# Wide attention on one core: the next pair's products moved behind the probability transpositions

## The chip, the cores and the metric

The kernel runs on one core of a Trainium2 chip. Its time is the device time of one execution in microseconds; the number that counts is the median of several runs. The engines of a core work side by side, each through its own list of instructions in order, and wait for one another by semaphores: TensorE (PE: matmuls and transpositions), VectorE (DVE), ScalarE (ACT), GpSimd (POOL) and SyncE (SP, which issues transfers).

## The reference, cut to what matters

A decoder of two layers on x of 4 x 256 x 128. The part that the change touches is the first two blocks, attention with 16 heads of 64, first of x on itself, then across to a context of 256 tokens:

```python
# self part: x -> layernorm(x + attention(x))
q, k, v = x @ Wq + bq, x @ Wk + bk, x @ Wv + bv          # 16 heads of 64
x = layernorm(x + softmax(q k^T / sqrt(64)) v @ Wo + bo)
# cross part: x -> layernorm(x + cross(x, ctx))
q, (k, v) = l2norm(ln(x) @ Wq) * q_scale, split(ln(ctx) @ Wkv)
k, v = concat(l2norm(k) * k_scale, null_k), concat(v, null_v)
x = layernorm(x + ln(softmax(8 * q k^T) v @ Wo))
```

Behind it come a narrow attention (heads of 8) with a mixture of experts, and a second layer (attention over each token's own rows, a gated product with the context, and a feed-forward net). The change leaves those as they are.

## The kernel before

All is float32. The wide attention is one loop of steps, the variable `s`, written out for each engine in its own block, and the order in which an engine's block is written is the order in which it works. A pair is two heads of one batch; the 4 batches have 8 pairs each in the self part (pairs 0 to 31) and in the cross part (32 to 63). The work on a pair is spread over steps: in step `s` TensorE makes, in this order,

- the scores of pair s-1 (L1086), into two of the four PSUM banks of `ring`;
- the pair s (`pair(s)`, L1052 to L1069): in the self part the products for queries (L1062) and keys (L1063), in the cross part two transpositions of keys (L1068), into the PSUM bank `misc`. Steps 0 to 2 make their pair ahead of the scores;
- the transposition of pair s-3's probabilities (L1101), into the two halves of `ptb`;
- a V product (L1112);
- the extras of the step: a K or Q product of the cross part into a `ring` bank (L1123, L1131; steps 20 to 51 have one each), and a user of `misc`: a quarter of an output projection (L1148), or transpositions and sums for the cross part (L1140, L1156, L1160, L1165, L1171, L1177);
- the weighted sum of pair s-4 (L1189).

The bank `misc` has one owner at a time. Whoever writes it first waits on `misc_free` for as many releases as it had owners before (`misc_bank`), in the order pair s, extra of step s, pair s+1. A pair is released by ScalarE when it has copied it out (in the self part two copies, L739 and L740; in the cross part one, L742), an extra by VectorE or ScalarE (L720 copies the null weights).

ScalarE's step is: copies of the V product and of the weighted sums (L704, L711 or L713), the pair's copies, the exponentials of pair s-1 (L755, with L752 ahead in the cross part), and copies of the K or Q product. VectorE's step is: copies of the transposed probabilities out of `ptb` (L1501), what it takes from `misc`, the reciprocal of the sums (L1519, in the cross part behind an addition, L1517), the row minima of the new scores (L1528, L1533), the normalisation of pair s-2's probabilities (L1545), and extras such as the statistics of the context in step 5 (L209).

The waits of TensorE around the change are these: the scores wait for the copies of their pair; the transpositions wait until the probabilities are normalised (`norm_done`) and until VectorE has emptied the half of `ptb` (`pt_free`); the V product waits for `o_free`, which ScalarE gives.

Of the kernel before, what the change touches and what calls it, by code (L numbers as in the profile page):

```python
# [92 lines left out]
def decoder(nc, t):  # L93
    ctx = ExitStack()
    with ctx:
# [130 lines left out]
        NP = 2 * B * PAIRS  # L226
# [215 lines left out]
        for piece in "".join(PIECES).split():  # L442
            kind, at = piece.split(":")
            n, _, k = at.partition(".")
            ORDER.append((kind, int(n), int(k or 0)))
# [65 lines left out]
        with nc.Block() as block:  # L511
# [282 lines left out]
            def _(pe):  # L794
# [6 lines left out]
                def misc_bank(key):  # L801
                    if misc_at[key]:
                        pe.wait_ge(misc_free, misc_at[key])
# [248 lines left out]
                def pair(s):  # L1052
                    bb, q = s // PAIRS, s % PAIRS
                    misc_bank(("pair", s))
                    if s == 2:
                        pe.wait_ge(loadW["A_wq"], 16)
                        pe.wait_ge(loadW["A_wk"], 16)
                    if s == PAIRS - 4:
                        pe.wait_ge(loadX, 16)
                    if bb < B:  # L1060
                        xb = xTa[:, bb * S:(bb + 1) * S]
                        nc.tensor.matmul(misc[:, 0:S], A_wq[:, q * P:(q + 1) * P], xb, start=True, stop=True)  # L1062
                        ins = nc.tensor.matmul(misc[:, S:2 * S], A_wk[:, q * P:(q + 1) * P], xb, start=True, stop=True)  # L1063
                    else:
                        if q == 0:
                            pe.wait_ge(khat_ready, 4 * (bb - B + 1))
                        for c in range(CB):
                            ins = nc.tensor.transpose(misc[:, c * P:(c + 1) * P], ktok[(bb - B) % 3][:, c, q * P:(q + 1) * P], ident[:, :])  # L1068
                    ins.then_inc(misc_done, 1)  # L1069

                for s in range(STEPS):
# [6 lines left out]
                    if 1 <= s <= NP:  # L1078
# [5 lines left out]
                        for c in range(CB):  # L1084
                            for h, rows_h in enumerate((slice(0, A), slice(A, P))):
                                ins = nc.tensor.matmul(banks[h][:, c * S:(c + 1) * S], qs[rows_h, c * P:(c + 1) * P], kT[g % 2][rows_h, :],  # L1086
                                                       start=True, stop=True)
                                if c == CB - 1:
                                    ins.then_inc(ring_done, 1)
                    if 3 <= s < NP:  # L1090
                        pair(s)
                    if TL <= s < NP + TL:
                        g = s - TL
                        pe.wait_ge(norm_done, g + 1)
                        if g == 0:
                            pe.wait_ge(cst, 2)
                        for c in range(CB):
                            if g >= 1:
                                pe.wait_ge(pt_free, CB * (g - 1) + c + 1)
                            for k in range(4):  # L1100
                                ins = nc.tensor.transpose(ptb[:, c, k * P:(k + 1) * P],  # L1101
                                                          probs[g % 4][:, c, k // 2, (k % 2) * P:(k % 2 + 1) * P], ident[:, :])
                            ins.then_inc(pt_done, 1)
                    if 1 <= s <= NP + TL and s >= 2:
                        pe.wait_ge(o_free, s - 1)
                    if s in v_at:
# [755 lines left out]
```

## Time and profile before

| | |
|---|---|
| median of 3 runs | 635.63 us (635.15 to 637.28) |
| the profiled execution | 636.51 us, of which the span is 634.70 |
| TensorE busy | 581.1 us (92%), 4102 matmul records |
| VectorE, ScalarE, GpSimd busy | 451.9 (71%), 398.4 (63%), 199.2 us (31%) |
| granted TensorE clock, mean | 0.978 of full |

The self part runs from about 9 to 171 us, the cross part to about 339, the rest to 634.7. PE in a profile row is a matmul, PEld its weight load, which can run beside an earlier matmul. A float32 matmul shows as two records. The end of a matmul is modelled, so starts are the surer numbers.

### The profile page before, as it was taken

To read this page: it belongs to the slowest core of one execution; us is meant where nothing else is said; L and a number is where in the kernel's file an instruction comes from. 1 tells how busy PE (TensorE), PEld (TensorE's weight loads), DVE (VectorE), ACT (ScalarE), POOL (GpSimd) and SP (SyncE) were. 2 spreads that over 40 slices of the span, in tenths; PEclk is the share of its full clock that TensorE was granted. 3 is DMA by queue.
4 is the path that set the end of the run, shared out by engine and by line. 5 is a ranking of instruction groups with operands and counts; after the bars stand their busy time and mean duration, and the time that the engine had idled before them with its cause. 6 is when DMAs were issued, how large, how long until landed. Compare 5 with 4: busy or idle time off the path is not lost.

```text
span 634.7 us, 12175 instructions
## 1 busy us (share of the span) xinstructions
PE 581.1 (92%) x4102; PEld 415.1 (65%) x4102; DVE 451.9 (71%) x1341; ACT 398.4 (63%) x1236; POOL 199.2 (31%) x265
## 2 busy tenths in 40 slices
PE   7999999999999999999898799887788995999996
PEld 6676776776776766767666566565688884445543
DVE  2989787776898988999989577879333465783402
ACT  4776667777778787777666467666566771434420
POOL 1243030131442343353504523242167443111101
PEclk9999999999999999999999899999799998899998
DMA  9400990000000000000000000194443820000000
GB/s 283 140 2 22 275 58 1 1 1 2 2 1 2 1 1 2 1 1 2 1 2 2 1 2 2 46 398 154 143 189 89 296 80 21 30 0 2 17 1 18
DMA packets 39662, 36.33 MB, mean 57 GB/s; under 512 B 12496, under 2 KB 34640, under 8 KB 39216
## 3 DMA queue, kind: packets, MB, share of 16 engines
q1 hardware_dynamic: 37840, 32.33, 18.6%
q0 software_dynamic: 1472, 3.05, 1.4%
q8 instruction: 34, 0.56, 0.4%
q14 instruction: 28, 0.23, 0.1%
q10 hardware_dynamic: 288, 0.16, 0.1%
HBM read 26.39 MB, written 9.14 MB: 56 GB/s over the span
## 4 chain that ended last, share of the span: by engine, by line
PE 64%; DVE 23%; ACT 8%; issue 3%; DMA 1%; POOL 1%; POOLq 0%; DVEq 0%; ACTq 0%; SPq 0%
PE ring L1035 9%; PE ring L1086 7%; PE obank L1189 7%; PE ptb L1101 6%; DVE arena L1528 4%; ACT arena L755 3%; PE ptb L1017 3%; DVE arena L1545 3%; PE misc L1148 3%; PE ring L1005 3%; PE obank L1112 3%; PE misc L1062 3%; PE misc L1063 2%; DVE arena L1350 2%; DVE arena L1501 2%
## 5 line engine op out<-in xcount | busy, mean ns | idle before, releaser
L755 ACT ACTIVATE arena<-ring,arena 128x256 f32<-128x256 f32 x256 | 128.9, 518 | 4.5 <-DVE arena L1528 4.4
L1528 DVE TENSOR_REDUCE arena<-ring 128x4 f32<-128x1024 f32 x56 | 68.2, 1218 | 36.0 <-PE ring L1086 35.7
L1501 DVE COPY arena<-ptb 128x512 f32<-128x512 f32 x128 | 81.8, 679 | 3.0 <-PE ptb L1101 2.9
L1545 DVE TENSOR_SCALAR arena<-arena 128x256 f32<-128x256 f32 x256 | 83.4, 370 | 0.0
L1086 PE MATMUL ring<-arena 64*128 64x256 f32 x512 | 72.6, 402 | 0.1
L1189 PE MATMUL obank<-arena 128*64 128x256 f32 x512 | 70.1, 395 | 0.0
L1101 PE MATMUL ptb<-ident,arena 128*128 128x128 f32 x512 | 67.3, 275 | 1.3 <-DVE arena L1545 1.3
L1101 PEld LDWEIGHTS ptb<-ident,arena 128*128 128x128 f32 x512 | 59.1, 142 | 5.4 <-DVE arena L1545 1.7
L1086 PEld LDWEIGHTS ring<-arena 64*128 64x128 f32 x512 | 44.1, 186 | 27.4 <-issue 21.8
L1035 PE MATMUL ring<-arena 128*128 128x512 f32 x128 | 55.8, 592 | 0.0
L294 POOL TENSOR_TENSOR arena<-arena,const 128x2 f32<-128x2 f32 x20 | 3.8, 191 | 158.7 <-DVE arena L1221 158.7
L755 ACT ACTIVATION_READ_ACCUMULATOR arena<-ring,arena 128x1 f32 x256 | 52.9, 207 | 0.0
L1189 PEld LDWEIGHTS obank<-arena 128*64 128x64 f32 x512 | 31.3, 137 | 22.5 <-issue 7.3
L1035 PEld LDWEIGHTS ring<-arena 128*128 128x128 f32 x128 | 24.2, 190 | 29.2 <-issue 28.2
L688 ACT ACTIVATE arena<-ring,arena 128x128 f32<-128x128 f32 x120 | 34.3, 371 | 10.0 <-PE ring L1005 10.0
L1112 PE MATMUL obank<-arena 128*128 128x256 f32 x128 | 38.9, 386 | 1.6 <-ACT arena L704 1.0
L739 ACT ACTIVATE arena<-misc,cols 128x256 f32<-128x256 f32 x32 | 15.2, 475 | 39.4 <-PE misc L1063 39.4
L1733 POOL DMA_INDIRECT yt<-arena x30 | 29.6, 988 | 30.3 <-DVE arena L1449 27.0
L1148 PEld LDWEIGHTS misc<-arena 128*128 128x128 f32 x256 | 33.3, 192 | 4.9 <-issue 3.8
L1766 POOL TENSOR_TENSOR arena<-arena,const 128x32 f32<-128x32 f32 x4 | 21.7, 5427 | 45.4 <-DVE arena L1493 45.4
L698 ACT ACTIVATE arena<-ring,cols 128x512 f32<-128x512 f32 x16 | 11.0, 687 | 39.7 <-PE ring L1035 39.7
L1148 PE MATMUL misc<-arena 128*128 128x128 f32 x256 | 33.7, 275 | 0.0
(293 smaller groups left out, 1236.7 us busy)
## 6 DMA issues: line engine op xcount, KB each, us to landing
arena<-in_M_pack_dram SPq DMA_DIRECT2D x22, 578.0 KB, 6.9
xs<-zero SPq DMA_DIRECT2D x2, 2640.0 KB, 17.1
arena<-in_F_h_dram SPq DMA_DIRECT2D x2, 1024.0 KB, 12.0
arena<-xs SPq DMA_DIRECT2D x2, 528.0 KB, 4.7
arena<-in_B_wkv_dram SPq DMA_DIRECT2D x1, 1024.0 KB, 10.1
arena<-yt SPq DMA_DIRECT2D x2, 512.0 KB
arena<-xs SPq DMA_DIRECT2D x14, 66.0 KB, 5.8
arena<-in_F_w_dram SPq DMA_DIRECT2D x3, 256.0 KB, 12.7
```

What stands on the lines that cost most here:

```text
L688: ins = nc.scalar.activation(mid[u % 3][:, hc, :], ring[:, u % 3, hc * P:(hc + 1) * P], ACT.Gelu, bias=b1[:, hc:hc + 1])
L755: ins = nc.scalar.activation(probs[g % 4][:, c, h, :], ring[:, ring_at["S", g, h] % RING, c * S:(c + 1) * S], ACT.Exp, bias=negmax[:, i, q ...
L1035: ins = nc.tensor.matmul(bank, w[:, kc, i * P:(i + 1) * P], src[:, hf, kc, :], start=kc == 0, stop=kc == FC - 1)
L1086: ins = nc.tensor.matmul(banks[h][:, c * S:(c + 1) * S], qs[rows_h, c * P:(c + 1) * P], kT[g % 2][rows_h, :], start=True, stop=True)
L1101: ins = nc.tensor.transpose(ptb[:, c, k * P:(k + 1) * P], probs[g % 4][:, c, k // 2, (k % 2) * P:(k % 2 + 1) * P], ident[:, :])
L1112: ins = nc.tensor.matmul(obank[:, S:2 * S], src, (A_wv if bb < B else B_wkv)[:, o:o + S], start=True, stop=True)
L1148: ins = nc.tensor.matmul(misc[:, 0:D], oT[b % 2][:, q, c * P:(c + 1) * P], wo[:, q, :], start=q % 4 == 0, stop=q % 4 == 3 and not with_null)
L1189: ins = nc.tensor.matmul(obank[h * A:(h + 1) * A, 0:S], vtok[bb % 2][:, kc, (2 * q + h) * A:(2 * q + h + 1) * A], probsT[g % 2][:, h, kc, ...
L1501: nc.vector.tensor_copy(probsT[g % 2][:, :, :, c * P:(c + 1) * P].rearrange("p h k q -> p (h k) q"), ptb[:, c, :].rearrange("p (k q) -> p ...
L1528: ins = nc.vector.tensor_reduce(dst[:, i1, q1, :, :].rearrange("p c h -> p h c"), ring[:, r:r + 2, :].rearrange("p h (c k) -> p h c k", c= ...
L1545: ins = nc.vector.tensor_scalar(a, a, rsum[:, i, q, k // 2, k % 2:k % 2 + 1], None, ALU.mult)
L1733: nc.gpsimd.indirect_dma_start(yt_dram[u // TILES], bass.IndirectOffsetOnAxis(unit_x(u)[:, D:D + 1].bitcast(I32), 0), ysb[:, u % YS, :], N ...
```

## The change

In the TensorE block the call of `pair(s)` for steps 3 to 63 moves from ahead of the probability transpositions to behind them. No other engine's list changes.

```diff
@@ -1087,8 +1087,6 @@
                                                        start=True, stop=True)
                                 if c == CB - 1:
                                     ins.then_inc(ring_done, 1)
-                    if 3 <= s < NP:
-                        pair(s)
                     if TL <= s < NP + TL:
                         g = s - TL
                         pe.wait_ge(norm_done, g + 1)
@@ -1101,6 +1099,8 @@
                                 ins = nc.tensor.transpose(ptb[:, c, k * P:(k + 1) * P],
                                                           probs[g % 4][:, c, k // 2, (k % 2) * P:(k % 2 + 1) * P], ident[:, :])
                             ins.then_inc(pt_done, 1)
+                    if 3 <= s < NP:
+                        pair(s)
                     if 1 <= s <= NP + TL and s >= 2:
                         pe.wait_ge(o_free, s - 1)
                     if s in v_at:
```

TensorE's list at the start, steps 3 and the scores of step 4, before (x8 are the transpositions of four blocks in each half):

```order
L1086 MATMUL ring<-arena 128x256 x4
L1062 MATMUL misc<-arena 128x256
L1063 MATMUL misc<-arena 128x256
L1101 MATMUL ptb<-ident,arena 128x128 x8
L1112 MATMUL obank<-arena 128x256
L1086 MATMUL ring<-arena 128x256 x4
```

and the same place now:

```order
L1086 MATMUL ring<-arena 128x256 x4
L1099 MATMUL ptb<-ident,arena 128x128 x8
L1062 MATMUL misc<-arena 128x256
L1063 MATMUL misc<-arena 128x256
L1112 MATMUL obank<-arena 128x256
L1086 MATMUL ring<-arena 128x256 x4
```

The transpositions (L1101, now L1099) stand right behind the scores, and the pair's two products between them and the V product.

In step 8 there is an extra that writes `misc`, a quarter of an output projection (L1148), and no K or Q product. Before:

```order
L1086 MATMUL ring<-arena 128x256 x4
L1062 MATMUL misc<-arena 128x256
L1063 MATMUL misc<-arena 128x256
L1101 MATMUL ptb<-ident,arena 128x128 x8
L1112 MATMUL obank<-arena 128x256
L1148 MATMUL misc<-arena 128x128 x4
L1189 MATMUL obank<-arena 64x256 x4
```

and now:

```order
L1086 MATMUL ring<-arena 128x256 x4
L1099 MATMUL ptb<-ident,arena 128x128 x8
L1062 MATMUL misc<-arena 128x256
L1063 MATMUL misc<-arena 128x256
L1112 MATMUL obank<-arena 128x256
L1148 MATMUL misc<-arena 128x128 x4
L1189 MATMUL obank<-arena 64x256 x4
```

Between the pair and the next owner of `misc` stood the transpositions and the V product; now the V product alone stands there.

## Rows read from the trace of the kernel before

**Rows 1.** Page, part 4: the chain that ended last, shares by engine

```profile
PE 64%; DVE 23%; ACT 8%; issue 3%; DMA 1%; POOL 1%; POOLq 0%; DVEq 0%; ACTq 0%; SPq 0%
```

**Rows 2.** Windows of the self and the cross part: busy time by engine (count), clock, DMA

```profile
8.90:171.00 162.10, 159.46 (x1073) 114.36 (x1072) 131.12 (x324) 115.18 (x394) 37.77 (x59) 1.00 0.34 63
171.00:339.00 168.00, 161.12 (x1178) 116.33 (x1176) 153.14 (x482) 127.32 (x427) 64.59 (x63) 1.00 0.01 1
```

**Rows 3.** Timeline of step 8: start us, us, engine line op out<-in count [idle <-releaser]

```profile
37.19 1.14 PE L1086 MATMUL ring<-arena 64*128 64x256 f32 x8
...
38.25 0.70 PE L1062 MATMUL misc<-arena 128*128 128x256 f32 x2
...
38.79 0.59 PE L1063 MATMUL misc<-arena 128*128 128x256 f32 x2
...
39.22 1.04 PE L1101 MATMUL ptb<-ident,arena 128*128 128x128 f32 x8
39.42 0.47 ACT L739 ACTIVATE arena<-misc,cols 128x256 f32<-128x256 f32 x1 [1.15 <-PE misc L1063]
...
39.79 0.47 ACT L740 ACTIVATE arena<-misc,cols 128x256 f32<-128x256 f32 x1
...
40.09 0.60 PE L1112 MATMUL obank<-arena 128*128 128x256 f32 x2
...
40.53 1.05 PE L1148 MATMUL misc<-arena 128*128 128x128 f32 x8
```

**Rows 4.** Timeline of TensorE in step 22, a step with a K product

```profile
113.19 1.02 PE L1123 MATMUL ring<-arena 128*128 128x512 f32 x2
114.04 1.05 PE L1148 MATMUL misc<-arena 128*128 128x128 f32 x8
```

**Rows 5.** Timeline of TensorE in step 64, which has no pair

```profile
339.20 1.13 PE L1086 MATMUL ring<-arena 64*128 64x256 f32 x8
340.27 1.09 PE L1101 MATMUL ptb<-ident,arena 128*128 128x128 f32 x8
341.20 0.60 PE L1112 MATMUL obank<-arena 128*128 128x256 f32 x2
```

**Rows 6.** Timeline of the start: steps 3 to 6, all engines

```profile
17.87 1.09 PE L1101 MATMUL ptb<-ident,arena 128*128 128x128 f32 x8 [1.32 <-DVE arena L1545]
...
19.32 1.14 PE L1086 MATMUL ring<-arena 64*128 64x256 f32 x8
...
22.48 0.47 ACT L755 ACTIVATE arena<-ring,arena 128x256 f32<-128x256 f32 x1
...
24.98 1.22 DVE L1528 TENSOR_REDUCE arena<-ring 128x4 f32<-128x1024 f32 x1 [0.20 <-PE ring L1086]
...
27.17 1.64 DVE L209 BATCH_NORM_STATS2 st<-ctx_tok 128x6 f32<-128x128 f32 x8
...
28.22 1.13 PE L1086 MATMUL ring<-arena 64*128 64x256 f32 x8
...
29.40 1.25 DVE L1501 COPY arena<-ptb 128x512 f32<-128x512 f32 x2
```

**Rows 7.** Groups of TensorE: L1062 in 17 to 171 us, L1068 in 171 to 296, 296 to 339

```profile
L1062 PE MATMUL misc<-arena 128*128 128x256 f32 x56 | 19.6, 431 | 0.3 <-DVE y L1470 0.2
...
L1068 PE MATMUL misc<-ident,arena 128*128 128x128 f32 x47 | 10.4, 301 | 3.3 <-ACT arena L720 2.0 <-ACT arena L728 0.7 <-DVE arena L1493 0.3
...
L1068 PE MATMUL misc<-ident,arena 128*128 128x128 f32 x18 | 3.9, 301 | 2.9 <-DVE y L1472 1.3 <-DVE xn_all L1478 0.9 <-ACT arena L720 0.8
```

**Rows 8.** Timeline of step 43: the copy that TensorE waits for

```profile
231.46 0.36 ACT L720 COPY arena<-misc 16x256 f32<-16x256 f32 x1
...
231.87 0.44 PE L1068 MATMUL misc<-ident,arena 128*128 128x128 f32 x2 [1.00 <-ACT arena L720]
```

**Rows 9.** Timeline of steps 59 and 60, ScalarE and VectorE

```profile
318.28 0.20 ACT L752 ACTIVATE arena<-arena 128x4 f32<-128x4 f32 x1 [1.03 <-DVE arena L1562]
...
320.70 0.16 DVE L1517 TENSOR_TENSOR arena<-arena 128x4 f32<-128x4 f32 x1 [0.73 <-ACT arena L755]
```

## The prediction

> **What bounds the kernel now.** I read the chain of waits first, then busy time by windows, then the time line of a few steps. The chain lies on TensorE for 64% of the span [rows 1]. In the self part TensorE counts as busy for 159.46 of 162.10 us, in the cross part for 161.12 of 168.00, at a granted clock of 1.00; VectorE stands at 131.12 and 153.14 [rows 2]. So in the self part TensorE is the path, and in the cross part VectorE comes close.
>
> A step of the self part is a fixed row of TensorE groups [rows 3]. In step 8 the scores start at 37.19, the pair's two products at 38.25 and 38.79, the probability transpositions at 39.22, the V product at 40.09, and the output projection (L1148), which writes the pair's bank `misc` again, at 40.53. ScalarE copies the pair out of that bank from 39.42 to 40.26 (39.79 + 0.47). The bank is therefore free 0.27 us before the projection wants it. That margin is what the change spends: it puts the transpositions, which stood between the pair and the next user of the bank, ahead of the pair.
>
> The moved piece is two matmuls or two transpositions with one wait on `misc_free`; it issues no DMA and passes no queue but TensorE's own. Nothing is added or removed.
>
> **Term A, the start: +2.5 us.** In step 3 the transpositions already wait for VectorE's first normalisation, with 1.32 us idle in front, and start at 17.87 [rows 6]. Before, the pair was done by then; now it stands behind that wait. The transpositions behind the scores take 0.93 us (340.27 to 341.20 [rows 5]), so the pair's products start at 18.80 and 19.23 (0.43 apart from the next group: 38.79 to 39.22 [rows 3]). The copies end 1.47 us after the second product starts (40.26 - 38.79 [rows 3]), at 20.70, and a released engine goes on some 0.05 later (231.46 + 0.36 to 231.87 [rows 8]). Step 4's scores need these copies: 20.76 against 19.32 [rows 6], +1.44.
>
> The exponentials of step 4 stand behind that step's pair copies on ScalarE. Its scores at 20.76 put its second product at 20.76 + 1.07 + 0.93 + 0.43 = 23.19, so the copies end at 24.66 where the exponentials started at 22.48 [rows 6]: 2.2 later. VectorE's step 5 hangs on them. Its reduction at 24.98 had 0.20 of idle in front, so it comes 1.4 to 2.0 later; I take 1.7. Behind it stands a burst for the context statistics (L209 at 27.17), then the copies of transposed probabilities at 29.40 [rows 6], which become 31.1. Step 6's transpositions overwrite that bank half by half. Its scores, 28.22 + 1.35 = 29.57, would allow them at 30.64; the first half is free at 31.7, the second at 32.35, so they end near 32.85 and not at 31.57: +1.3. Less a few 0.04 (term C), step 7 begins 2.5 us late. Bounds: 1.4, if step 6 waits for nothing, and 2.7.
>
> **Term B, ten new waits: +6.2 us.** Of steps 8 to 19, ten (8 to 11, 13 to 17, 19) have another user of `misc` and no K or Q product ahead of it. In the new order the second product starts 1.07 + 0.93 + 0.43 = 2.43 us after the scores' start; its copies end 1.47 later, plus 0.05: the projection starts at 3.95 to 3.96 instead of 3.34 (40.53 - 37.19 [rows 3]). That is +0.62 a step. Behind the waiting projection stand the weighted sums and the next scores, for which VectorE's next reduction waits; nothing else runs on TensorE meanwhile, so it is paid in full: 10 x 0.62 = 6.2. Bounds: 5.3 (the release costs nothing, and one long user loses less) and 7.2 (the first weights of the projection are no longer loaded under a running matmul, 0.1 each). From step 20 to 31 each step has a K or Q product first, 0.85 us (113.19 to 114.04 [rows 4]); 0.43 + 0.43 + 0.85 = 1.71 after the second product exceeds 1.53, so nothing waits there. Where a step has no product of that sort and no user, the next scores come 1.9 us or more after it: no wait.
>
> **Term C, a better sequence: -0.9 us.** The first matmul behind the scores pays a little. First product to V product now: 40.09 - 38.25 = 1.84, with 1.06 ahead, 2.90 in all [rows 3]; in the new order 1.07 + 0.93 + 0.43 + 0.43 = 2.86. Some 15 self steps that A and B don't count gain 0.04, 0.6 in all, and 0.3 us of pair waits there [rows 7] disappear under the transpositions. Bounds: 0 and 1.5. In the cross part the two orders cost the same.
>
> **Term D, the cross part: -1.7 us.** Here the pair (L1068) does wait for `misc`: 3.3 us before 296 us and 2.9 behind it [rows 7]. The largest are of the kind of step 43, where the null-weight copy on ScalarE ends at 231.82 and TensorE starts at 231.87 with 1.00 us idle [rows 8]. In the new order up to 0.93 us of transpositions run in that gap; what they need from VectorE is ready, since VectorE copies at each step's beginning. That returns 2.4 us by step 51, less than the waits since some reductions are bound by VectorE. Then steps 52 to 63 have users of `misc` without K or Q, as in term B, but with one pair copy, not two: by their time lines, read as in term B, I count +0.15, +0.23 and +0.34 for steps 52, 53 and 63, and nothing between 296 and 331. There the loop runs through VectorE and ScalarE: the exponentials begin at 318.28 on VectorE's word, and VectorE waits 0.73 us for their end before its next step, at 320.70 [rows 9]. So the 2.9 us returned to TensorE there buy nothing. Bounds: 0, and 6.0 if all that fits under the transpositions counts.
>
> **Sum.** 2.5 + 6.2 - 0.9 - 1.7 = +6.1 us. The profiled execution took 636.51 us (span 634.70, 1.81 around it): 642.6. It lies 0.88 over the median of 635.63, so for a median of runs I say **641.7**. Nothing behind 339 us changes in order, and it starts by what the wide part releases; I take the shift as handed on whole.
>
> **The rivals.** First, not slower: the cross part returns all its waits. That decides at 296 us: if TensorE, not the loop of VectorE and ScalarE, sets the pace there, 6.0 comes back in place of 1.7, and the sum is +1.8: 637.4, within what can be told from no change. For it speaks that TensorE's idle time there is real; against it the 0.73 us that VectorE waits for ScalarE.
>
> Second, TensorE has room and swallows term B: its busy time hides pauses in which the queue does other work. Then +6.2 becomes 0 and the time 635.5, no change. Against it: in step 8 each group starts at its normal distance from the one before, with no slack. The Trainium skill, Perfetto Trace Analysis, "Identifying the Most-Contended Engine", says that matmul busy time is a poor measure of TensorE's headroom and the busy share of weight loads a better one. By that rule the self part has room, 114.36 of 162.10 us being 71%, and the sum would be this rival's; the spacing of the groups in rows 3 is the trace's word against it.
>
> Third, worse: the transpositions stand 0.97 us earlier in each step and wait for VectorE again, as in step 6, wherever VectorE has extra work (steps 10, 16 and 18, three times 1.3): +3.9, 645.6. It decides where a copy ends later than 1.07 us behind the scores' start. After step 7 TensorE is already 2.5 us late, which speaks against it.
>
> **Chances.** Forecast 0.76, with its own range of 639.5 to 644; first rival 0.10, second 0.04, third 0.10. A difference under 0.3% (1.9 us) can't be told from none. Faster needs B at its low end and D at its high end together: 0.03. Within 0.3%: most of the first two rivals, 0.10. Slower: 0.87. The range 637.6 to 645.2 takes in most of the first and half of the third.
>
> **What would show it.** In the changed profile: L1148, L1160, L1165 and L1156 in ten self steps with idle time until ScalarE's second pair copy (L740), near 0.5 to 0.6 each, where there was none. The transpositions in step 3 at 17.87 as before, and in step 6 waiting for the copy L1501. The idle before L1068 down from 6.2 to under 1 us. The self part longer by 7 to 8 us, the cross part shorter by 1 to 2. The forecast is wrong if the projections start on time, if ScalarE begins its pair copies later than the pair's end, or if the cross part shrinks by more than 4.

## The result, and the profile after

| | before | after |
|---|---|---|
| median | 635.86 us (4 runs, 635.15 to 637.28) | 643.97 us (4 runs, 641.94 to 644.90) |
| the profiled execution, span | 634.70 us | 642.70 us |
| start of step 64, behind the last moved pair | 339.20 us | 346.54 us |

The ratio is 1.0116, with a 95% interval of 1.0079 to 1.0153: slower by 8.1 us between medians, where +6.1 was predicted. The chain of waits still lies on TensorE, for 65% of the span, where it was 64% [rows 1]. Where the time went is read best between starts of steps (the scores, L1086), since starts are the sure numbers in a TensorE row. In the windows below each line begins at the start of step 1, 8, 20, 32 and 52 and ends at the next; the columns are the length, busy time (and instructions) of TensorE, its weight loads, VectorE, ScalarE and GpSimd, the granted clock, DMA share and GB/s. Before:

```profile
8.90:37.19 28.29, 25.91 (x167) 17.38 (x167) 24.85 (x62) 21.22 (x78) 9.79 (x10) 1.00 0.52 159
37.19:99.24 62.05, 61.79 (x437) 45.74 (x435) 52.82 (x131) 40.78 (x146) 11.45 (x37) 1.00 0.65 91
99.24:170.05 70.81, 70.81 (x466) 50.55 (x464) 52.56 (x129) 52.42 (x171) 16.53 (x13) 1.00 0.00 1
170.05:280.31 110.26, 107.08 (x765) 77.24 (x763) 99.76 (x312) 86.28 (x280) 46.36 (x42) 1.00 0.00 1
280.31:339.20 58.89, 55.19 (x424) 39.78 (x422) 54.46 (x176) 41.97 (x150) 18.43 (x22) 1.00 0.01 2
```

and after:

```profile
8.91:39.56 30.65, 25.66 (x168) 17.53 (x167) 25.05 (x63) 20.12 (x74) 10.76 (x11) 1.00 0.48 147
39.56:107.95 68.39, 63.41 (x437) 45.04 (x435) 53.82 (x131) 41.39 (x149) 10.24 (x36) 1.00 0.60 83
107.95:178.20 70.25, 70.25 (x466) 50.55 (x465) 52.75 (x128) 51.37 (x171) 16.54 (x13) 1.00 0.01 1
178.20:286.74 108.54, 107.72 (x765) 77.33 (x763) 99.36 (x311) 86.97 (x280) 45.85 (x42) 1.00 0.00 1
286.74:346.54 59.80, 57.68 (x425) 39.19 (x423) 55.09 (x177) 42.80 (x152) 18.96 (x22) 1.00 0.01 2
```

The lengths differ by +2.36, +6.34, -0.56, -1.72 and +0.91 us. Most of the loss stands in steps 8 to 19, where TensorE's busy time grows by only 1.62: the rest is idle. The start adds 2.36, and steps 20 to 51 give 2.28 back. Step 8 in the time line after (start, duration, engine, line, operation, idle before it and its releaser), to be laid beside [rows 3]:

```profile
39.56 1.13 PE L1086 MATMUL ring<-arena 64*128 64x256 f32 x8
...
40.62 1.09 PE L1099 MATMUL ptb<-ident,arena 128*128 128x128 f32 x8
...
41.55 0.60 PE L1062 MATMUL misc<-arena 128*128 128x256 f32 x2
...
41.98 0.59 PE L1063 MATMUL misc<-arena 128*128 128x256 f32 x2
...
42.42 0.59 PE L1112 MATMUL obank<-arena 128*128 128x256 f32 x2
42.62 0.47 ACT L739 ACTIVATE arena<-misc,cols 128x256 f32<-128x256 f32 x1 [1.10 <-PE misc L1063]
42.99 0.47 ACT L740 ACTIVATE arena<-misc,cols 128x256 f32<-128x256 f32 x1
...
43.51 0.97 PEld L1148 LDWEIGHTS misc<-arena 128*128 128x128 f32 x8 [0.90 <-ACT arena L740]
43.51 1.16 PE L1148 MATMUL misc<-arena 128*128 128x128 f32 x8 [0.50 <-ACT arena L740]
...
44.60 1.08 PE L1189 MATMUL obank<-arena 128*64 128x256 f32 x8
```

The projection L1148 starts 3.95 us behind the scores (43.51 - 39.56), where it was 3.34, and directly behind the end of L740 (42.99 + 0.47). Its weight load starts with it, and the weighted sum follows 1.09 later. In step 8 before, the weights of L1148 were loaded 0.22 ahead of its start at 40.53 [rows 3], and the weighted sum followed 0.98 behind that start:

```profile
40.31 1.08 PEld L1148 LDWEIGHTS misc<-arena 128*128 128x128 f32 x8
...
41.51 1.08 PE L1189 MATMUL obank<-arena 128*64 128x256 f32 x8
```

The groups of TensorE in the self part show the same wait for all four kinds of users of `misc` (busy, mean ns of one, idle ahead and releaser):

```profile
L1099 PE MATMUL ptb<-ident,arena 128*128 128x128 f32 x232 | 31.8, 280 | 3.4 <-DVE arena L1545 2.3 <-DVE arena L1501 1.1
...
L1148 PE MATMUL misc<-arena 128*128 128x128 f32 x96 | 13.3, 281 | 3.0 <-ACT arena L740 3.0
...
L1165 PE MATMUL misc<-arena 128*16 128x128 f32 x16 | 1.9, 273 | 0.5 <-ACT arena L740 0.5
L1160 PE MATMUL misc<-ident,hat 128*128 128x128 f32 x8 | 1.3, 286 | 1.0 <-ACT arena L740 1.0
...
L1156 PE MATMUL misc<-ident,xhat 128*128 128x128 f32 x4 | 0.8, 286 | 0.5 <-ACT arena L740 0.5
```

The waits of the pair itself are gone, those of the cross pair (L1068, 3.3 and 2.9 us in [rows 7]) too; the reader finds them below as what they became.

### The profile page after: what moved, and what is told of

It is laid out like the page before. It is cut to its first block, busy times and chain, and to the rows that moved or that the text cites. A ratio compares the mean times of both kernels' runs of the same rounds, so it can differ in the third digit from the quotient of the medians.

```text
span 642.7 us, 12175 instructions
## 1 busy us (share of the span) xinstructions
PE 585.6 (91%) x4102; PEld 415.9 (65%) x4102; DVE 453.7 (71%) x1341; ACT 398.4 (62%) x1236; POOL 199.1 (31%) x265
## 4 chain that ended last, share of the span: by engine, by line
PE 65%; DVE 19%; ACT 10%; issue 3%; DMA 1%; POOL 0%; POOLq 0%; DVEq 0%; ACTq 0%; SPq 0%
PE ring L1035 9%; PE ring L1086 8%; PE obank L1189 7%; PE ptb L1099 7%; ACT arena L755 4%; PE misc L1148 4%; PE ptb L1017 4%; PE ring L1005 3%; DVE arena L1528 3%; DVE arena L1545 2%; PE obank L1112 2%; PE misc L1062 2%; PE misc L1063 2%; PE ring L1025 2%; PE ring L1123 2%
## 5 line engine op out<-in xcount | busy, mean ns | idle before, releaser
L1501 DVE COPY arena<-ptb 128x512 f32<-128x512 f32 x128 | 81.8, 680 | 2.7 <-PE ptb L1099 2.7
L1099 PE MATMUL ptb<-ident,arena 128*128 128x128 f32 x512 | 70.9, 282 | 3.6 <-DVE arena L1545 2.3
L1086 PE MATMUL ring<-arena 64*128 64x256 f32 x512 | 72.6, 402 | 0.7 <-ACT arena L740 0.5
L1099 PEld LDWEIGHTS ptb<-ident,arena 128*128 128x128 f32 x512 | 55.4, 142 | 25.6 <-issue 21.6
L1086 PEld LDWEIGHTS ring<-arena 64*128 64x128 f32 x512 | 44.2, 186 | 28.0 <-issue 21.6
L1148 PEld LDWEIGHTS misc<-arena 128*128 128x128 f32 x256 | 32.4, 191 | 12.4 <-ACT arena L740 7.3
L1148 PE MATMUL misc<-arena 128*128 128x128 f32 x256 | 34.9, 279 | 3.6 <-ACT arena L740 3.0
```

The costliest lines, as they stand in the source:

```text
L1099: ins = nc.tensor.transpose(ptb[:, c, k * P:(k + 1) * P], probs[g % 4][:, c, k // 2, (k % 2) * P:(k % 2 + 1) * P], ident[:, :])
L1148: ins = nc.tensor.matmul(misc[:, 0:D], oT[b % 2][:, q, c * P:(c + 1) * P], wo[:, q, :], start=q % 4 == 0, stop=q % 4 == 3 and not with_null)
L1501: nc.vector.tensor_copy(probsT[g % 2][:, :, :, c * P:(c + 1) * P].rearrange("p h k q -> p (h k) q"), ptb[:, c, :].rearrange("p (k q) -> p ...
```

## The experiments

All times are compared with the kernel before on the same chip; its median there was 635.8 to 638.4 us.

**A third place for the pair.** The first three kernels were meant to keep the order of before in some steps. My edit put the pair ahead of the scores in those steps, not between scores and transpositions, so what was expected of them was for other kernels:

```diff
-                    if s < 3:
+                    behind = s >= 32        # second kernel: s >= 3 and not in the ten; third: 12, 18, 20 to 51
+                    if s < NP and not behind:
                         pair(s)
```

> The new order in the cross steps 32 to 63 alone. Theory: steps 32 to 51 give back 1.7 us and steps 52 to 63 cost 0.9, as read from the step starts of the changed kernel; step 64 begins 0.8 us earlier than before (338.4 for 339.2) and the time is 0.8 us lower, near 635.0, within what counts as no change. Rival: all waits of the cross pair come back once the self part no longer delays them: 3 to 6 us lower, 630 to 633.

> The new order in all steps but the ten self steps 8 to 11, 13 to 17 and 19, whose pair stands ahead of the transpositions as before. Theory: these ten waits are worth 6.8 us; the start still costs 2.4, the rest gives back 1.0 and 0.8, so step 64 begins 0.5 us later than before (339.7) and the time is near 636.5. Rival: the lateness comes from the start and from ScalarE's later exponentials in every step; then at least half of the 7.3 us stays: step 64 at 343 or later, time 639.5 or more.

> The new order only where the trace of the changed kernel shows a gain: self steps 12, 18 and 20 to 31, and cross steps 32 to 51. Theory: 0.5 us in steps 12 and 18, 0.5 in 20 to 31, 1.7 in 32 to 51 come back: step 64 begins 2.7 us earlier than before, near 336.5, and the time is near 633 (0.4 per cent faster). Rival: these gains were waits that only the lateness from the steps before had made room for; then step 64 is within 0.8 us of before and the time within 635 to 636.5.

Measured: 656.82 us (ratio 1.034, 1.0295 to 1.0384), 647.85 (1.018, 1.0144 to 1.0217) and 660.41 (1.0369, 1.0316 to 1.0422). Their times say nothing on those theories, though in the first of them the steps from 32 on stand as meant and take about what they take in the true kernel below (against before, 1.74 us less to step 52 and 0.88 more behind it). But the three show what the bank `misc` does on its other side. The groups of TensorE in the first of them, self part: the pair's first product waits for VectorE, which has not yet taken the last extra out of the bank.

```profile
L1062 PE MATMUL misc<-arena 128*128 128x256 f32 x46 | 16.5, 442 | 14.5 <-DVE y L1471 5.7 <-DVE arena L1482 3.4 <-DVE y L1469 2.4
```

14.5 us of waiting, where the order of before has 0.3 [rows 7]. The pair has one owner of the bank before it and one behind it. Ahead of the scores it waits for the one, behind the transpositions the other waits for it; the old place lay in between.

**Term B.** The ten steps in the true order of before, with the pair between scores and transpositions:

```diff
+                    behind = s not in (8, 9, 10, 11, 13, 14, 15, 16, 17, 19)
+                    if 3 <= s < NP and not behind:   # between the scores and the transpositions
+                        pair(s)
```

> The new order in all steps but the ten self steps 8 to 11, 13 to 17 and 19, which keep the order of before. Theory: the ten waits, 6.8 us, are gone: from the start of step 8 to that of step 20 the kernel takes what before takes or up to 0.5 less (62.05 us or a little under, for 68.39 with the change), and the time is 6 to 7 us lower than with the change, near 637. Rival: lateness from the start and from later exponentials spreads over every step; then at least half of the 6.8 us stays in these steps, time 640 or more.

Measured: 636.63 us, ratio 1.0001 (0.9983 to 1.0019). From step 8 to step 20 it takes 61.55 us, 0.50 less than before; counted from step 8, step 64 begins 6.76 us earlier than with the change. So the loss is in these ten steps, and leaves with them. Whether it is the wait, the next kernel tells: the pair stays behind the transpositions, and the weighted sum goes between the pair and the bank's next user.

```diff
+                    sum_first = s in (8, 9, 10, 11, 13, 14, 15, 16, 17, 19)
+                    if sum_first and TL < s <= NP + TL:
+                        weighted_sum()
                     for e in misc_extras[s]:
...
+                    if not sum_first and TL < s <= NP + TL:
+                        weighted_sum()
```

> The changed kernel, and in the same ten self steps the weighted sum (four key-value products, 1.1 us) stands ahead of the other user of misc, not behind it; the pair stays behind the transpositions. Theory: the user of misc then comes after ScalarE's second copy, its wait and the uncovered weight load go, and about 6.8 us come back: step 64 near 339.7, time near 637. Rival: what costs is that the pair's copies push ScalarE's exponentials and VectorE's next reduction back, and not the wait on TensorE; then moving the weighted sum changes little: step 64 stays at 345 or later, time 642 or more.

Measured: 636.24 us, ratio 1.0022 (0.9994 to 1.0049). From step 8 to 20 it takes 62.70 us for 68.39: 5.7 of the 6.8 expected come back. In step 8 (here the weighted sum is L1140 and the projection L1160):

```profile
40.45 0.59 PE L1112 MATMUL obank<-arena 128*128 128x256 f32 x2
...
40.97 1.08 PE L1140 MATMUL obank<-arena 128*64 128x256 f32 x8
41.02 0.47 ACT L740 ACTIVATE arena<-misc,cols 128x256 f32<-128x256 f32 x1
...
41.98 0.97 PEld L1160 LDWEIGHTS misc<-arena 128*128 128x128 f32 x8 [0.39 <-issue]
41.99 1.16 PE L1160 MATMUL misc<-arena 128*128 128x128 f32 x8
```

The projection starts 0.50 after the copy's end and waits for nothing. Each such step but step 13 still costs 0.10 to 0.15 over before: the first weights of the projection are again loaded with it and not ahead of it, so the weight load does not come back with the wait (the next scores follow it at 43.07, 1.08 later, where 0.98 was the distance behind it before). The weighted sum, too, starts 0.52 behind the V product, where the projection stood 0.44 behind it before. The opposite dose, a longer copy:

```diff
-  nc.scalar.activation(qT[s % 2][:, :], misc[:, 0:S], ...)
+  for w in (0, P):
+      nc.scalar.activation(qT[s % 2][:, w:w + P], misc[:, w:w + P], ...)     # and the same for kT
```

> The changed kernel, with each of ScalarE's two copies of a self pair issued as two halves (128x128). An estimate from rows of the trace: a 128x128 ScalarE copy takes 0.37 us for 0.47, and the next begins 0.10 before its end, so four halves end 0.34 us later than two whole copies. Theory: the ten waits grow by 0.34 each, so that from the start of step 8 to that of step 20 it takes 71.8 us for 68.39; and steps 20 to 31, whose next user of misc starts 1.71 us behind the second product, begin to wait, by up to 0.26 each, 2 to 3 us in all; time 648 to 651. Rival: the price of the new order is its sequence on TensorE and not the end of these copies; then both stretches grow by less than 1 us.

Measured: 650.61 us, ratio 1.0236 (1.0173 to 1.03). Nine of the ten steps cost 0.97 to 1.02 over before, where they cost 0.67 to 0.72, and step 13 0.82 for 0.52: +0.30 each (0.34 expected). Steps 8 to 20 take 71.41 us for 68.39. From step 20 to 32 it takes 71.83 for 70.25, +1.58 (2 to 3 expected): some of these steps, whose K or Q product covered the copies, now wait too. The end of L740 sets the price.

**Term D.** The new order in the cross part alone (the edit is the one above with `behind = s >= 32`):

> The new order in the cross steps 32 to 63 alone; every self step in the order of before (scores, pair, transpositions). Theory: between the starts of steps 32 and 64 the program gets 0.8 us shorter (1.7 back by step 52, 0.9 lost behind it); time 0.8 lower than before, about 635, within what counts as no change. Rival: once the self part does not delay them, all waits of the cross pair come back: 3 to 6 us shorter between these starts, time 630 to 633.

Measured: 636.76 us, ratio 0.9993 (0.997 to 1.0016). From step 32 to step 64 it takes 0.72 us less than before: -1.67 to step 52, +0.95 behind it. The steps that give something back are four (37, 43, 45 and 51: 0.34, 0.52, 0.35 and 0.51), in this kernel and in the changed one alike. So it does not hang on the self part, and the rival's 3 to 6 us are not there.

**Only where it gains**, with `behind = s in (12, 18) or 20 <= s <= 51`:

> The new order only where the trace of the changed kernel shows a gain: self steps 12, 18 and 20 to 31, and cross steps 32 to 51; all others in the order of before. Theory: 0.5 us in steps 12 and 18, 0.5 in 20 to 31, 1.7 in 32 to 51: from the start of step 8 to that of step 64 it takes 2.7 us less than before, time near 633 (0.4 per cent faster). Rival: these gains were waits for which only the lateness from the steps before had made room; then it is within 0.8 us of before, time 635 to 636.5.

Measured: 634.90 us, ratio 0.9965 (0.994 to 0.999), where a time near 633 was expected. From step 8 to 64 it takes 2.39 us less than before, 0.3 less than expected: step 52, whose pair is back at its old place, loses the 0.30 that it loses in the new one. And with steps 52 to 63 in the new order, the weighted sum first there:

> As the kernel with the quiet steps, and steps 52 to 63 in the new order too, with the weighted sum there ahead of the other user of misc. Theory: in steps 52 to 63 the new order costs 0.9 us by the wait of that user on ScalarE's pair copy; with the weighted sum in between this wait is covered, so from step 52 to step 64 it takes 0 to 1 us less than before, and from step 8 on 2.7 to 3.7 less; time near 632.5. Rival: there the loop through VectorE and ScalarE sets the pace, not TensorE; then steps 52 to 64 take as long as before or up to 0.9 more, and the time is 633 to 634.

Measured: 633.91 us, ratio 0.9952 (0.9927 to 0.9977). From step 52 to 64 it takes 0.96 us more than before, as with the new order alone: there the rival was right, and covering the wait of the bank's user buys nothing. By the steps this kernel is slower than the one with the quiet steps; its lower median does not come from there, and the intervals overlap. Both are a little faster than the kernel before, with intervals that end at 0.999 and 0.998.

**Term A.** The new order in steps 4 to 7 alone (`behind = 4 <= s <= 7`), executed once:

> The new order in steps 4 to 7 alone, step 3 and all from 8 on as before. Read at the step starts. As the prediction had it: step 6's transpositions wait for VectorE's copy because step 3 made VectorE late; with step 3 as before, step 7 begins at most 0.3 us later than before. Rival: VectorE's burst for the context statistics alone makes that copy late for transpositions that come right behind the scores; then step 6 costs 0.8 to 1.1 us by itself.

Measured: 638.74 us in one execution, whose step 3 had none of the stall told of in the last section; so it is compared with the kernel with the cross part alone, which had none there either. Step 7 begins 2.33 us later: 1.39 in step 4, whose transpositions now wait as long for VectorE's copy, and 0.99 in step 6. Of the 1.39 up to 0.5 may be owed to GpSimd's addition (last section): it holds the first normalising instruction of step 4 for 0.96 us here and for 0.44 there. In the time line of step 6 the copy is L1504 and the transpositions L1102:

```profile
27.16 1.14 PE L1086 MATMUL ring<-arena 64*128 64x256 f32 x8
...
28.04 0.64 DVE L212 BATCH_NORM_AGGREGATE mv<-st 128x2 f32<-128x6 f32 x8
...
28.59 1.26 DVE L1504 COPY arena<-ptb 128x512 f32<-128x512 f32 x2
...
29.40 1.16 PE L1102 MATMUL ptb<-ident,arena 128*128 128x128 f32 x8 [1.11 <-DVE arena L1504]
```

The rival holds: VectorE's burst for the context statistics ends so late that transpositions right behind the scores wait, whatever step 3 does. Step 6 takes 5.65 us here as in the changed kernel. Lateness of VectorE has a small part in it: the copy starts 1.43 us behind the scores, where it was 1.18 before (29.40 - 28.22 [rows 6]), so of a wait of 1.11 some 0.25 come from that, by an estimate from these rows.

## Why the prediction was right, and where its terms were off

**Term A, +2.5: measured +2.41** by step 7, 2.36 by step 8, counted from step 1. Step 4 starts 1.38 later (1.44 said). The transpositions of step 3 wait till 17.82 as said (17.87 before, [rows 6]), and the scores then wait 0.50 for L740. Step 6 costs 1.12 (1.3 said), but its cause was put wrongly: not, in the main, a VectorE that step 3 had made late, but the burst L209 and L212, as the kernel from step 4 on showed. And the size has luck in it: the 1.32 us of idle time that the sum started from were the stall of the last section, which the profiles of before and after both had by chance. Where neither execution had it, the same change costs 1.7 to 1.9 from the start of step 3 to that of step 7: 18.80 us in the kernel with the ten steps as before and 19.01 in the one with the sum first, against 17.08 in the one with the cross part alone.

**Term B, +6.2: measured +6.84** (0.72, 0.72, 0.67, 0.67, 0.52, 0.72, 0.72, 0.72, 0.72 and 0.67 by the ten steps). The wait was as worked out: the user of `misc` starts at 3.95. What was mis-sized is the weight load: I kept its 0.1 in the upper bound (7.2), and it is paid in full, 1.09 for 0.98 in step 8. Step 13, with the eight products of the null value (L1165, 16 records), loses least.

**Term C, -0.9: measured -1.05:** 0.14 and 0.35 in steps 12 and 18, and 0.56 in steps 20 to 31 (0.04 to 0.05 each).

**Term D, -1.7: measured -0.81.** Steps 32 to 51 gave 1.72 where the prediction had 2.4. In step 43 TensorE's wait of 1.00 us [rows 8] is gone, but only 0.52 came back:

```profile
237.54 1.13 PE L1086 MATMUL ring<-arena 64*128 64x256 f32 x8
...
238.61 1.09 PE L1099 MATMUL ptb<-ident,arena 128*128 128x128 f32 x8
...
239.27 0.36 ACT L720 COPY arena<-misc 16x256 f32<-16x256 f32 x1
...
239.68 0.44 PE L1068 MATMUL misc<-ident,arena 128*128 128x128 f32 x2
239.79 0.36 ACT L713 COPY arena<-obank 128x256 f32<-128x256 f32 x1
...
240.20 0.30 PEld L1112 LDWEIGHTS obank<-arena 128*128 128x128 f32 x2 [0.32 <-ACT arena L713]
240.20 0.70 PE L1112 MATMUL obank<-arena 128*128 128x256 f32 x2
```

The key transpositions start 2.14 us behind the scores in both kernels (231.87 - 229.73 before): ScalarE's copy L720 still sets that point. The transpositions of probabilities now fill the gap, but the V product then waits for the next copy on ScalarE, L713, which ends at 240.15: it comes 0.52 behind the pair, where 0.22 is the distance without a wait (244.92 to 245.14 in step 44). Its weights are loaded with it, too. Step 51 is the same (a wait of 0.31 for L713, 0.52 back). So the step of the prediction that failed is the one that let up to 0.93 us of transpositions count as returned: it asked what they need from VectorE, and not what the V product behind them needs from ScalarE. Behind step 52 the prediction had +0.15, +0.23 and +0.34 for steps 52, 53 and 63 and nothing between; measured are +0.30, +0.12 and +0.40, +0.07 in step 54, and +0.01 in sum over steps 55 to 62 (steps 55 and 56 lose 0.40 each, later ones give it back). In steps 52 to 63 the pair's 3.4 us of waiting vanished from TensorE, and new waits took part of their place:

```profile
L1112 PE MATMUL obank<-arena 128*128 128x256 f32 x24 | 7.7, 402 | 1.1 <-ACT arena L713 1.1
...
L1148 PE MATMUL misc<-arena 128*128 128x128 f32 x48 | 6.8, 286 | 0.7
```

**The sum.** The terms give 2.36 + 6.84 - 1.05 - 0.81 = 7.34, and step 64 starts 7.34 us later. The prediction's +6.1 lacks the weight load of term B (0.6) and the 0.9 of term D: the self part grew by 8.14 (7 to 8 said), and the cross part shrank by 0.81 (1 to 2 said). Both misses go the same way, and the measured 643.97 lies at the upper end of the forecast's own 639.5 to 644. The last 0.66 between the spans (8.00) came behind step 64, where the order is the same; the section below shows that this part varies by more than that from one execution to the next.

**The rivals.** TensorE has no room in the self part: the wait was paid whole, and the loss went with the wait. The Trainium skill, Perfetto Trace Analysis, "Identifying the Most-Contended Engine", takes the busy share of weight loads as the better measure of TensorE's headroom; here that share was 71% over the self part [rows 2], and the wait was paid in full all the same: the trace disagrees with the reading that such a share leaves room for a wait. The third rival's extra waits for VectorE in steps 10, 16 and 18 did not come: L1099 waits for L1501 1.1 us in all, in step 6. The first rival wanted 6.0 us back in the cross part: four steps gave 1.7, and the steps behind step 52 took 0.9 of it.

## What to carry to other kernels

A buffer with one owner at a time has a margin on both sides of each owner; read both from the time line before moving one, since work taken from between two owners is lost cover for the second. An idle gap that is filled gives back less than its length when the operation that waited still starts at the same point; ask what starts earlier, and what the operation behind it waits for. A wait read from one execution can be chance: look for it in a second one before it goes into a sum. And a move that pays in some steps and costs in others can be made by step: here only in the steps whose cover was long enough.

## What the runs showed of the chip

**A stall of VectorE at 15 us.** In four of the profiles (before and after among them) the normalisation of step 3, four instructions, takes 3.2 to 3.3 us; in the others 1.13. Before:

```profile
14.54 3.28 DVE L1545 TENSOR_SCALAR arena<-arena 128x256 f32<-128x256 f32 x4
...
15.05 2.34 POOL L1659 TENSOR_TENSOR x_res<-x_res,rows 128x1024 f32<-128x1024 f32 x1 [13.17 <-DMA rows<-in_rows_dram]
```

and in the kernel with the new order in the cross part alone:

```profile
14.10 1.13 DVE L1548 TENSOR_SCALAR arena<-arena 128x256 f32<-128x256 f32 x4
...
15.32 2.36 POOL L1662 TENSOR_TENSOR x_res<-x_res,rows 128x1024 f32<-128x1024 f32 x1 [13.44 <-DMA rows<-in_rows_dram]
```

Where GpSimd's addition, which starts when its row of the input has landed, begins inside the normalisation, VectorE goes on only when the addition has ended. Where it begins in the normalisation's last instruction or behind it, nothing of step 3 is held, and step 4 starts 1.54 us earlier in the order of before; what is left of the addition can then hold the first normalising instruction of step 4 (0.39 to 0.96 us for 0.34, in six profiles). In all ten profiles in which the whole addition holds such an instruction, the instruction ends 0.15 us behind the addition. VectorE's reductions (L1531 in this kernel) keep their 1.19 us beside the same addition. The Trainium skill, SBUF — State Buffer, "SBUF: two separate sides", says that GpSimd and those instructions of VectorE that need it share one pair of ports, and that whichever starts first holds the pair for its whole length. The trace agrees: in the kernel before, 2.34 us of addition from 15.05 on, and one instruction of the normalisation stands from 15.06 to 17.55. Two kernels issue the addition in eight pieces:

```diff
-                nc.gpsimd.tensor_tensor(x_res[:, :, :], x_res[:, :, :], rowb("A_bo", NC), ALU.add)...
+                for i in range(NC):
+                    nc.gpsimd.tensor_tensor(x_res[:, i:i + 1, :], x_res[:, i:i + 1, :], rowb("A_bo", 1), ALU.add)...
```

> The kernel with the quiet steps, and GpSimd's one addition over x_res (128x1024, 2.35 us, at 15 us) issued as eight of 128x128. In some executions VectorE's normalisation in step 3 (four instructions, 1.13 us) takes 3.28 us, from the moment this addition begins to its end. Theory: the addition holds an SBUF port that the normalisation needs, for one whole instruction; with pieces the normalisation waits for one piece at a time, ends 1 to 2 us earlier in such executions, and the slow value no longer appears: median 633 to 634 for the 634.9 of the quiet steps, lowest as there. Rival: VectorE is held by something else at that time (the burst of loads); then the normalisation still takes over 3 us in the profile and the median is as with the quiet steps.

> The kernel before, with GpSimd's addition over x_res in eight pieces of 128x128 and nothing else. Theory (one whole addition holds an SBUF port that VectorE's normalisation in step 3 needs): step 4 begins 1.4 to 1.6 us earlier than in the profile of before, as in the executions where the normalisation takes 1.13 us; the median is 0.5 to 1.5 us lower, and the highest time comes down by about as much. Rival: the gain of the kernel with the quiet steps and the pieces comes from the quiet steps alone; then the median is within 0.5 us of before and the highest time as before.

Measured: 633.51 us, ratio 0.9949 (0.9926 to 0.9971), 632.48 to 634.99 over 12 runs, for the quiet steps with pieces; 636.74, ratio 0.9986 (0.9955 to 1.0017), 635.46 to 638.29, for the pieces alone, beside 632.75 to 641.61 for the kernel before. The normalisation of step 3 took 1.13 in both profiles, but there the pieces began in its last instruction or behind it, so this does not tell the two theories apart. Step 4 does: its normalisation ran beside the pieces, and took 1.74 us with the quiet steps and 1.56 with the pieces alone. In the first:

```profile
15.61 3.56 POOL L1663 TENSOR_TENSOR x_res<-x_res,rows 128x128 f32<-128x128 f32 x8 [13.73 <-DMA rows<-in_rows_dram]
...
17.13 1.74 DVE L1548 TENSOR_SCALAR arena<-arena 128x256 f32<-128x256 f32 x4
```

Taken one by one, its second to fourth instruction end at 17.93, 18.40 and 18.86, and pieces end at 17.78, 18.25 and 18.71, each 0.15 earlier. So it is the addition that holds VectorE, one instruction of GpSimd at a time, and not a burst of loads; that what it holds is a port, no run here shows. The pieces have a price: together they take 3.5 us for 2.35, and step 4 lasts 4.88 and 5.06 us, where it takes 4.45 to 4.55 in the same order with the whole addition and no stall in step 3. The times spread less with pieces, at both ends, and so does the granted clock over these executions (0.975 to 0.983 with the pieces alone, 0.970 to 0.988 before); a lower median from the pieces alone is not shown, and what narrows the spread stays open.

**The part behind step 64** runs in one order in all kernels, and took from 293.8 to 301.5 us in the 14 profiles (295.50 before, 296.16 after). What goes with the length is the granted clock: its mean over this part is 0.97 in the three shortest (293.8 to 294.2) and 0.94 in the longest, and TensorE's busy time there grows from 250.5 to 259.3 us. The window that begins 100 us behind the start of step 64, in the kernel with the cross part alone (297.9 in all):

```profile
436.74:456.74 20.00, 14.46 (x109) 11.08 (x101) 10.47 (x43) 10.27 (x29) 2.44 (x4) 0.74 0.33 100
```

and in the kernel with the copies in halves (293.8):

```profile
453.60:473.60 20.00, 12.95 (x108) 10.53 (x107) 10.47 (x43) 12.28 (x35) 3.25 (x5) 0.91 0.46 136
```

The mean granted clock is 0.74 and 0.91 of full speed there, a mix of its two levels, 2.4 and 1.2 GHz. TensorE is busy for only 14.46 and 12.95 of these 20 us, and how long the lower level lasts differs from one execution to the next. Times of one kernel differ by up to 9 us on one chip, while from step 8 on what a step adds repeats to 0.05 us between kernels with the same order there; so the starts of the steps told more here than the times.
